# Chunk 2's attention recurrence moved behind the first feed-forward product, with an order of its own for the first unit

**Trace summary.** One profiled execution on the slowest core, in us unless ns is written; L12 is line 12 of the kernel. 1 busy time (PEld: TensorE's weight loads), 2 busy tenths in 40 slices (PEclk: granted clock), 3 DMA queues, 4 the chain that ended last, 5 costly groups with the idle time before them and its releaser, 6 DMA issues.

```text
span 416.2 us, 5935 instructions; the slowest of 8 cores (411.7 to 416.2 us)
## 1 busy us (share of the span) xinstructions
PE 313.5 (75%) x2262; PEld 255.9 (61%) x2262; DVE 268.8 (65%) x615; ACT 182.2 (44%) x316; POOL 92.3 (22%) x111
## 2 busy tenths in 40 slices
PE   0008598116967539795679999999999999999982
PEld 0006487014856427684458888888888788888861
DVE  2997599499899786997789688655244660021025
ACT  1650672676716272023559217482124354345322
POOL 5000000220000000000345203544131566435310
PEclk9999959556798968898899999999999999999996
DMA  7782108694300000000025301635122156433001
GB/s 184 206 270 106 30 26 257 226 324 154 101 1 3 0 4 3 1 3 0 7 96 143 85 27 31 173 101 153 50 64 89 50 146 187 149 107 121 0 0 50
DMA packets 11375, 38.80 MB, mean 93 GB/s; under 512 B 1360, under 2 KB 1872, under 8 KB 11344
## 3 DMA queue, kind: packets, MB, share of 16 engines
q0 software_dynamic: 6048, 22.02, 17.9%
q1 hardware_dynamic: 4864, 16.13, 12.3%
q10 hardware_dynamic: 432, 0.23, 0.4%
HBM read 37.33 MB, written 1.05 MB: 92 GB/s over the span
## 4 chain that ended last, share of the span: by engine, by line
PE 61%; DVE 23%; ACT 5%; DMA 5%; issue 4%; SPq 0%; DVEq 0%; ACTq 0%
PE wide L1669 43%; PE bank L1669 18%; DMA st<-w_ffn 4%; DVE tz L962 3%; DVE pw L961 2%; ACT st L471 2%; DMA EX<-a_re 1%; DVE kk L1298 1%; DVE pw L990 1%; DVE sw L1210 1%; DVE pw L991 1%; DVE zb L961 1%; DVE gt L1347 1%; DVE kk L1301 1%; DVE e L1219 1%
## 5 line engine op out<-in xcount | busy, mean ns | idle before, releaser
L416 POOL TENSOR_TENSOR G<-gt,G 128x512 fp32r<-128x512 f32 x32 | 42.4, 1324 | 154.9 <-DVE G L1352 136.5
L1669 PE MATMUL wide<-G,ring 128*128 128x512 f32 x256 | 61.8, 397 | 0.0
L1669 PE MATMUL wide<-H,ring 128*128 128x512 f32 x256 | 61.7, 397 | 0.0
L1669 PEld LDWEIGHTS wide<-H,ring 128*128 128x128 f32 x256 | 48.1, 188 | 10.1
L1669 PEld LDWEIGHTS wide<-G,ring 128*128 128x128 f32 x256 | 48.0, 188 | 10.2 <-DVE gt L1347 0.2
L1669 PE MATMUL wide<-hx,ring 128*128 128x512 f32 x128 | 34.4, 427 | 9.5 <-DVE gt L1347 5.2
L471 ACT ACTIVATE st<-st 128x1024 uint16<-128x1024 uint16 x22 | 29.0, 1339 | 28.3 <-DMA st<-w_ffn 28.3
L1669 PE MATMUL bank<-kk,wcs 128*128 128x256 f32 x128 | 33.0, 403 | 8.3 <-DVE kk L1301 8.3
L1669 PEld LDWEIGHTS wide<-hx,ring 128*128 128x128 f32 x128 | 25.7, 206 | 17.2 <-DVE gt L1347 6.5
L1669 PE MATMUL bank<-xn,wcs 128*128 128x256 f32 x128 | 31.9, 397 | 3.9 <-issue 3.9
L425 POOL DMA_DIRECT2D ring<-w_ffn x40 | 22.5, 567 | 53.8 <-PE wide L1669 53.4
(11 more groups left out here) (220 smaller groups left out, 541.5 us busy)
## 6 DMA issues: line engine op xcount, KB each, us to landing
ring<-w_ffn POOLq DMA_DIRECT2D x40, 512.0 KB, 3.8
st<-w_ffn SPq DMA_DIRECT2D x22, 512.0 KB, 5.9
wcs<-w_cs SPq DMA_DIRECT2D x1, 2048.0 KB, 12.5
W<-w_ffn POOLq DMA_DIRECT2D x2, 512.0 KB, 7.8
out<-hres SPq DMA_DIRECT2D x4, 256.0 KB, 2.0
W_tm<-w_tm SPq DMA_DIRECT2D x1, 768.0 KB, 9.2
cin<-c_in SPq DMA_DIRECT2D x1, 516.0 KB, 7.4
bm<-b_ri ACTq DMA_DIRECT2D x1, 129.0 KB, 4.0
```

The costliest lines, as they stand in the source:

```text
L416: eng.tensor_tensor(split_to(u, i, 1), gt[:, i % 2, 0:width(u)], split_to(u, i, 0), ALU.subtract).then_inc(*ffn_pool.step(f"l{i}"))
L1669: return eng.matmul(out_, w, x, start=start, stop=stop, **kws)
```

**Old kernel.**

| | before |
|---|---|
| time, median of 3 runs | 417.72 us |
| time of the profiled execution | 418.18 us |
| span of the profiled core (slowest of 8, 411.7 to 416.2) | 416.2 us |
| TensorE matmul busy | 313.5 us (75%) |
| VectorE busy | 268.8 us (65%) |
| ScalarE busy | 182.2 us (44%) |
| GpSimd busy | 92.3 us (22%) |
| chain that ended last: PE, DVE, ACT | 61%, 23%, 5% |

**Reference program.**

```python
h = _L0_tok_ref(log_dt, inv_A_real, A_imag, B_ri, x, 256)     # K = 2 Re(sum C B dA^l)
# attention: kvr = layernorm(x) @ W_tm; k, v, r mixed with x_prev
#   y, state = _wkv(time_decay, time_first, k, v)              # stabilized recurrence
#   x = x + sigmoid(r) * y
#   kk = layernorm(x) @ W_cm, mixed with xp; x = x + sigmoid(rr) * (relu(kk)**2 @ W_cp)
h = layernorm(h + attention(h))
# feed-forward, 256 -> 1024 -> 1024 -> 1024 -> 256
#   f = silu(w1 h) * (w2 h); f = gelu(h1 f); f = gelu(h2 f); f = w3 f
h = layernorm(h + feed_forward(h))
```

**Modification.**

`opening` on VectorE, ScalarE and TensorE loses chunk 2's recurrence; on TensorE chunk 2's three projections (`a_kvr`) move behind chunk 1's statistics. A new `first_unit` on each of the three engines writes out unit 0 and replaces two calls of `stages`; the last unit still uses `stages`. Chunk 2's projections get other PSUM banks, with waits to match. The arithmetic stays the same.

```diff
-            return (2, 3, S_ST)[j] if n < CH - 1 else KVR[j]
+            return ((2, 3, S_ST), (S_G, S_ST, S_A), KVR)[max(n - 1, 0)][j]
...
 # ScalarE
                 s4_x(3, 0)
                 b_sq3(1, 1)
                 b_rstd3(1, 1)
+                s4_x(3, 1)
+                tables(SILU)
+
+            def first_unit():
...
+                a_x(3, 1)
+                silu(0, 1, 2, 3, 4, 5, 6, 7)
+                tables(LN_EXP)
                 a_decay(2, 0)
-                s4_x(3, 1)
+                a_sq(3, 1)
                 a_log_sum(2, 0)
+                a_rstd(3, 1)
                 a_factors(2, 0)
-                tables(SILU)
+                tables(GELU)
+                a_tanh_r(2, 0)
+                a_tanh_y(2, 0)
+                gelu(1, 0, 1, 2)
+                b_sq(2, 0)
+                b_prev(2, 0)
+                a_prev(3, 1)
+                tables(LN_EXP)
+                b_rstd(2, 0)
+                tables(GELU)
+                gelu(1, 3, 4)
+                b_tanh_r(2, 0)
+                gelu(1, 5)
+                tables(LN_EXP)
+                a_exp(3, 1)
+                tables(GELU)
+                a_tanh_r(3, 1)
+                a_tanh_y(3, 1)
+                gelu(1, 6, 7)
+                b_sq3(2, 0)
+                b_sq(3, 1)
+                b_prev(3, 1)
+                tables(LN_EXP)
+                b_rstd3(2, 0)
+                b_rstd(3, 1)
+                tables(GELU)
+                gelu(2, 0, 1, 2)
+                b_tanh_r(3, 1)
+                gelu(2, 3, 4, 5, 6)
+                b_sq3(3, 1)
+                gelu(2, 7)
+                tables(LN_EXP)
+                b_rstd3(3, 1)
...
 # VectorE
                 b_relu(1, 0)
-                a_norm(2, 0)
                 products("pw", 3, 16)
                 finished("pw", 3)
                 b_relu(1, 1)
                 low_weights(3)
                 b_relu(1, 2)
-                a_mix(2, 1)
                 mid_weights(3)
                 b_relu(1, 3)
                 products("zb", 3, 16)
                 finished("zb", 3)
                 b_xx(1, 1)
-                a_mix(2, 2)
                 b_res(1, 1)
-                a_mix(2, 0)
                 b_center3(1, 1)
-                wkv_max(2, 0)
+                a_norm(2, 0)
                 b_newton3(1, 1)
                 b_result(1, 1)
+                a_mix(2, 1)
+                a_mix(2, 2)
+                a_mix(2, 0)
+
+            def first_unit():
...
+                a_sum(3)
+                gates(0, 1)
+                wkv_max(2, 0)
+                gates(2, 3, 4)
+                a_center(3, 1)
+                gates(5, 6, 7)
                 wkv_sum(2, 0)
+                a_sum_sq(3)
                 wkv_bb(2, 0)
+                a_norm(3, 1)
                 wkv_new(2, 0)
                 wkv_aa(2, 0)
                 wkv_gap(2, 0)
+                wkv_out(2, 0)
+                wkv_val(2, 0)
+                wkv_res(2, 0)
+                b_sum(2, 0)
+                b_center(2, 0)
+                b_sum_sq(2)
+                b_norm(2, 0)
+                a_mix(3, 1)
+                a_mix(3, 2)
+                a_mix(3, 0)
+                b_relu(2, 0)
+                wkv_max(3, 1)
...
 # TensorE
                         if CH >= 2:
-                            eng.wait_ge(att_vec.sem, att_vec.value("k1", CH - 2))
+                            eng.wait_ge(front_vec.sem, front_vec.value("nv", CH - 2))
...
                 b_cm(1, 2)
-                a_kvr(2, 0, 1)
                 b_cp(1, 1)
                 b_cm(1, 3)
                 b_cp(1, 2)
-                a_kvr(2, 0, 2)
                 b_cp(1, 3)
-                a_kvr(2, 0, 0)
                 s4_tok(3, 0)
                 b_mean3(1, 1)
                 s4_tok(3, 1)
                 b_var3(1, 1)
+                a_kvr(2, 0, 1)
+                a_kvr(2, 0, 2)
+                a_kvr(2, 0, 0)
+
+            def first_unit(lows):
...
+                w(0, 1, 2, 3, 4)
+                a_mean(3, 1)
+                w(5, 6, 7)
+                for blocks in (range(FT - 1), [FT - 1]):
+                    for m in range(2):
+                        c_k(0, m, 0, lows, blocks)
+                k(0, 1)
+                k(1, 1)
+                k(2, 0)
+                a_var(3, 1)
+                k(2, 1)
+                k(3, 0, 1)
+                k(4, 0, 1)
+                b_mean(2, 0)
+                k(5, 0)
+                b_var(2, 0)
+                k(5, 1)
+                a_kvr(3, 1, 1)
+                a_kvr(3, 1, 2)
+                a_kvr(3, 1, 0)
+                b_cm(2, 0)
+                k(6, 0)
...
+                h(2, 1)
+                h(3, 0, 1)
+                b_cm(3, 0)
+                h(4, 0)
...
+                b_cp(3, 3)
+                h(6, 0, 1)
+                b_mean3(3, 1)
+                h(7, 0, 1)
+                b_var3(3, 1)
+                for m in range(8):
+                    c_y(0, m, lows)
```

More of the change, by code:

```diff
@@ L345, in build, with last_unit @@
         block = ctx.enter_context(nc.Block())
[L347 to L351, removed]
+        def last_unit(stages):
+            for j in range(2):
+                stages(NU - 1, j)
         def chunk(dram, n):
@@ L833, in opening, with silu, gelu @@
                 b_rstd3(1, 1)
+                s4_x(3, 1)
+                tables(SILU)
+            def first_unit():
+                def silu(*tiles):
+                    for m in tiles:
+                        c_silu(0, m)
+                def gelu(layer, *tiles):
+                    for m in tiles:
+                        c_gelu(0, layer, m)
+                a_x(3, 1)
+                silu(0, 1, 2, 3, 4, 5, 6, 7)
+                tables(LN_EXP)
                 a_decay(2, 0)
-                s4_x(3, 1)
+                a_sq(3, 1)
                 a_log_sum(2, 0)
+                a_rstd(3, 1)
                 a_factors(2, 0)
-                tables(SILU)
+                tables(GELU)
[31 more added lines that the diff above has]
+                b_rstd3(3, 1)
             opening()
-            straight(stages)
+            first_unit()
+            last_unit(stages)
             tables(LN_EXP)
@@ L1534, in opening, with gates @@
                 b_xx(1, 1)
-                a_mix(2, 2)
                 b_res(1, 1)
-                a_mix(2, 0)
                 b_center3(1, 1)
-                wkv_max(2, 0)
+                a_norm(2, 0)
                 b_newton3(1, 1)
                 b_result(1, 1)
+                a_mix(2, 1)
+                a_mix(2, 2)
+                a_mix(2, 0)
+            def first_unit():
+                def gates(*tiles):
+                    for m in tiles:
+                        c_gate(0, m)
+                a_sum(3)
[4 more added lines that the diff above has]
+                gates(5, 6, 7)
                 wkv_sum(2, 0)
+                a_sum_sq(3)
                 wkv_bb(2, 0)
+                a_norm(3, 1)
                 wkv_new(2, 0)
@@ L1546, in opening @@
                 wkv_gap(2, 0)
+                wkv_out(2, 0)
[10 more added lines that the diff above has]
+                wkv_max(3, 1)
+                b_relu(2, 1)
+                wkv_sum(3, 1)
+                b_relu(2, 2)
+                wkv_bb(3, 1)
+                b_relu(2, 3)
+                wkv_new(3, 1)
+                wkv_aa(3, 1)
+                wkv_gap(3, 1)
+                b_xx(2, 0)
+                b_res(2, 0)
+                b_sum3(2)
+                wkv_out(3, 1)
+                wkv_val(3, 1)
+                b_center3(2, 0)
+                wkv_res(3, 1)
+                eng.wait_ge(res_vec.sem, res_vec.value("x1s", CH - 1))
+                eng.tensor_copy(x1w[:, 1, :, NT], x1_first[:]).then_inc(*first_vec.step("fix"))
+                b_sum3_sq(2)
+                b_sum(3, 1)
+                b_center(3, 1)
+                b_sum_sq(3)
+                b_newton3(2, 0)
+                b_norm(3, 1)
+                b_result(2, 0)
+                b_relu(3, 0)
+                b_relu(3, 1)
+                b_relu(3, 2)
+                b_relu(3, 3)
+                b_xx(3, 1)
+                b_res(3, 1)
+                b_sum3(3)
+                b_center3(3, 1)
+                b_sum3_sq(3)
+                b_newton3(3, 1)
+                b_result(3, 1)
             def stages(u, j):
@@ L1832, in a_kvr @@
                 elif j == 2:
+                    if n == CH - 2:
+                        eng.wait_ge(mix_vec.sem, mix_vec.value("k5", n - 1))
                     if n >= 1:
@@ L1838, in a_kvr @@
                 else:
+                    if n == CH - 2:
+                        eng.wait_ge(mix_vec.sem, mix_vec.value("k7", n - 1))
                     if n >= 1:
@@ L2183, in mixed, with w, k, h @@
                 b_var3(1, 1)
+                a_kvr(2, 0, 1)
+                a_kvr(2, 0, 2)
+                a_kvr(2, 0, 0)
+            def first_unit(lows):
+                def w(*tiles):
+                    for m in tiles:
```

(49 more changed lines are left out.)

**Outcome.** Change in run time: +1.9%.

The kernel after takes 426.2 us (two launches, 425.72 and 426.70) against 418.37 us before: ratio 1.0189, 95% interval 1.0141 to 1.0236, slower.

A forecast was written before the change was run, and what follows sets the result against it. VectorE was taken to bound the opening, TensorE the feed-forward part from 220 to 404 us. The first product's eight tiles ending 12 us earlier, less 4 us given back, made 8 us: 409.5 us, range 405.5 to 414.5.

The forecast's parts named there:

- the first feed-forward product would start about 4 us earlier, near 190: Unit 0's first product, w0 to w7, was at 193.39 us; tables freed of chunk 2's work should start it near 190.
- its eight tiles would end near 207, 12 us earlier: End of unit 0's first product, 219.27 us before; with gates at once, it should end near 207, 12 us earlier.
- 4 us would be given back behind it: Loss set against the 12 us gain: some 1.5 us of statistics products plus 2.5 us of hand-offs.
- 1.5 for statistics products: Some 1.5 us given back for small statistics products that now fall behind the first product.
- 2.5 for hand-offs between engines: 2.5 us given back: ScalarE holds first GELU tiles; norms of chunks 2 and 3 must reach their first channel products.
- unit 1 would move with what stands in front of it: Chunk 3's result ends 0.7 us before unit 1 starts; its place is kept, so unit 1 should move up too.
- The way to slower that was named: ScalarE holds GELU tiles behind a late recurrence in k and h products, 5 us or more each: 420 us; slower 0.06.

**Why the prediction was wrong.**

The prediction was 409.5 us, 8 us faster; measured were 426.2 us, 1.9% slower.

- That the first feed-forward product would start about 4 us earlier, near 190: this held. It starts at 184.0 to 189.4 us on the six cores that are read of the profiled execution, 188.5 to 193.4 before; 3.7 us earlier in the median.
- That its eight tiles would end near 207, 12 us earlier: nearly. They end at 204.5 to 209.7 us, some 11 us earlier in the median, though the product takes 18.8 to 20.4 us and not 17, because one tile still waits 3.0 to 3.1 us for its gate. That gate stands on VectorE behind a scan and its differences, which the prediction had seen; beside GpSimd the scan took 2.34 us in place of 1.24, and with GpSimd's subtraction cut to 8 of 512 columns the wait was 2.0 us.
- That 4 us would be given back behind it, 1.5 for statistics products and 2.5 for hand-offs between engines: this is the step that failed, and the term that failed is the 2.5 us. From the first product's end to the start of unit 1, the second half of the positions, the kernel after takes 118.1 us where before took 102.1, so 16 us were given back. Of these 11.6 us are waits of TensorE for other engines on the longest of the six cores, and about 1.8 are eight products that ran slowly behind the longest wait. The norms of chunks 2 and 3, which the prediction named in this term, did not reach their products in time. Of statistics products only one more falls into that stretch.
- That unit 1 would move with what stands in front of it: this held, but it moved the other way, since it starts 5 to 6 us later.
- The way to slower that was named, ScalarE holding GELU tiles that TensorE waits for by 5 us or more in two products, cost 0.47 us at the one tile where it showed. The order of ScalarE and VectorE did cost, but through what stands ahead of the norms' reciprocal roots.

The main cause of the slowdown is that the attention and channel-mixing steps of chunks 2 and 3 on VectorE now fall beside GpSimd's subtractions, which make the low parts of the GELU tiles, and are held up by them. Three steps of chunk 2's recurrence took 1.60, 1.82 and 1.69 us in place of 0.69, the two scalings of chunk 3's norm 5.01 in place of 0.74, and TensorE stood still for 3.4 and 4.3 us behind them. With GpSimd's subtraction cut to 8 of 512 columns the kernel after took 415.36 us, 0.8% faster than before, while the same cut in the kernel before was worth 0.2%, with an interval that includes no change. With two waits that only make GpSimd start its bursts behind those steps, and all work kept, it took 417.26 us, 0.3% faster than before. The second cause is the written order of ScalarE and VectorE. With six of their lines moved alone the kernel took 422.23 us, 0.8% slower than before; the order is worth 2.9 us of the 16 while GpSimd's subtractions are in the way and 5.6 us when they are cut. With the cut and the moved lines together the stretch from the first product's end to unit 1 took 104.4 us, 2.3 us more than before, of which 1.3 are two waits. With all work kept the two remedies did not add: the two waits on GpSimd and the moved lines together took 417.02 us, no better than the waits alone, because a moved step (3.88 us in place of 0.69) met the burst that had been held back.

The prediction gives GpSimd no part in its sum; 2.5 us for hand-offs leaves no room for steps of VectorE that take longer at their new place than alone. The profile of the kernel before already showed such steps. VectorE's timeline on core 7 of the kernel before, GpSimd's beside it:

```profile
207.29 0.68 DVE L1250 SCALAR_TENSOR_TENSOR e<-e,vw 128x512 f32<-128x512 f32 x1
208.08 1.59 DVE L1256 SCALAR_TENSOR_TENSOR e<-rw,e 128x512 f32<-128x512 f32 x1
...
228.05 3.33 DVE L1284 TENSOR_SCALAR xn<-xn,prm 128x256 f32<-128x256 f32 x2
```

```profile
207.46 1.66 POOL L416 TENSOR_TENSOR G<-gt,G 128x512 fp32r<-128x512 f32 x1 [0.45 <-DVE G L1352]
...
228.11 1.28 POOL L416 TENSOR_TENSOR H<-gt,H 128x512 fp32r<-128x512 f32 x1 [1.39 <-ACT gt L652]
...
229.94 1.28 POOL L416 TENSOR_TENSOR H<-gt,H 128x512 fp32r<-128x512 f32 x1
```

A late step of chunk 2's recurrence took 1.59 us beside one subtraction there, and the two scalings of its norm 3.33 beside two. In the kernel before most of that chain ran in the opening, where GpSimd had nothing to do: its first subtraction starts at 203.19 us. The change moved the chain to where GpSimd works.

The waits cost once more through the clock: the eight products behind the 4.3 us wait ran at a granted clock of 0.51 to 0.56, mostly the 1.2 GHz level, and took 3.68 us in place of 1.89.

**What to carry to other kernels.**

Before a chain is moved, look at which engines work at its new place, and take its durations from rows where the same neighbours were busy. Here that was VectorE beside GpSimd, where steps of 0.69 us took 1.6 to 1.8 us and, in two other orders, 3.88 and 4.32. An engine with slack can be told by a wait to do its bursts after the step that the bottleneck needs: two waits on GpSimd were worth 2% here (426.2 against 417.26 us). Judge a new order by whose wait ends last at each hand-off: in three of the orders tried here, the step that was freed only made way for another that met the next burst.

**What the runs showed of the hardware.**

A single short instruction of VectorE was held through more than one of GpSimd's. The view of one line, the scaling of 128x256, on core 2 of the kernel after, 280 to 292 us (durations least, median and most):

```profile
L1333 DVE TENSOR_SCALAR xn<-xn,prm x2: 1390/2547/3704, 283.9 to 285.3; 128x256 f32<-128x256 f32 x2
```

Two scalings that take 0.74 us together when alone took 1.39 and 3.70. The second began at 285.26, while GpSimd issued a DMA (285.14 to 285.71), and ended at 288.96, behind two further subtractions and the DMA issue between them (285.73 to 288.80). A lock held for one instruction, as the Trainium skill, SBUF — State Buffer, section Who interferes with whom, tells it, would have let it in between these two subtractions; the measurement differs. A DMA issue alone did not hold VectorE in the kernel after with the subtraction cut to 8 columns: a step of 128x512 (`hres`) took its 0.68 us from 281.94 while GpSimd issued a DMA from 281.97 to 282.54. What kept the scaling out between the two subtractions was not tried.
